# Two heads of four by DMA in the odd groups of the first attention layer, and the loads placed around them

## The edit

In the first layer (`a == 0`) units 2 and 6 of each odd group go by DMA too, eight units more, 24 instead of 16. The staging of the f16 parts gets a second buffer, used in turn, so a split waits for the transposes of the unit two before. Two more units of probabilities and one more split head of V get homes in memory that is free at the time. The loads of later weights and of adjacency rows are put behind an odd group's last transposes or among even groups, the load of `x_rows` goes from behind unit 8 to behind unit 4, and the stacking of the late Q from behind unit 8 to behind unit 14; GpSimd splits later weights in even groups only, and three of the later weights (`down` 1 to 3) are loaded and split in the second layer.

```diff
 def by_dma(a, u):
-    return u % 4 == 0 and (a != 1 or u // 8 % 2 == 1)
+    odd = u // 8 % 2 == 1
+    return (u % 4 == 0 and (a != 1 or odd)) or (a == 0 and odd and u % 4 == 2)
...
-FIRST_PIECES = {0: ("V", 2), 1: ("V", 3), 7: ("Q", 0), 11: ("Q", 1), 15: ("kw", 0)}
+FIRST_PIECES = {0: ("V", 2), 1: ("V", 3), 7: ("Q", 0), 11: ("Q", 1), 13: ("kw", 0)}
...
-LATE = ([("fc", 0)] + [("up", i) for i in range(4)] + [("down", i) for i in range(4)] + [("qkv1", i) for i in range(3)]
-        + [("qkv2", i) for i in range(3)])
+LATE = ([("fc", 0)] + [("up", i) for i in range(4)] + [("down", 0)] + [("qkv1", i) for i in range(3)]
+        + [("down", i) for i in range(1, 4)] + [("qkv2", i) for i in range(3)])
...
+    def staged_parts(a, u):
+        if a:
+            return [split_p[a][:, part] for part in range(2)]
+        return [split_first[(DMA_NTH[a, u] - 1) % 2][:, part] for part in range(2)]
...
-            LATE_BEHIND = {4: (0,), 8: (1, 2), 12: (3, 4), 20: (5,), 28: (6, 7), 36: (8,), 44: (9, 10), 52: (11,)}
-            for u in range(0, UNITS, 4):
-                sp_turn_unit(sp, 0, u)
+            LATE_BEHIND = {4: (0, 1), 16: (2, 3), 20: (4,), 32: (5,), 36: (6,), 48: (7,), 52: (8,), 62: (9,)}
+            for u in range(0, UNITS, 2):
+                if by_dma(0, u):
+                    sp_turn_unit(sp, 0, u)
                 if u == 0:
                     sp_load_adj(sp, 3)
-                if u == 8:
+                if u == 4:
+                    sp.dma_start(x_sb[:, :, :], t["x_rows"]).then_inc(x_in, 16)
+                if u == 14:
                     for g in range(2):
                         sp_stack_late_q(sp, g)
-                    sp.dma_start(x_sb[:, :, :], t["x_rows"]).then_inc(x_in, 16)
                 for i in LATE_BEHIND.get(u, ()):
                     sp_load_late(sp, i)
...
-                if u % 16 == 12:
+                if u % 16 == 14:
                     pair_done(0, u // 16)
...
             def split_unit(a, u):
-                before = [v for b, v in DMA_UNITS[:nth - 1] if b == a][-1:]
+                earlier = [v for b, v in DMA_UNITS[:nth - 1] if b == a]
+                before = earlier[-1:] if a else earlier[-2:-1]
                 pool.wait_ge(a_exp, exps_before[a] + u + 1)
+                if earlier:
+                    pool.wait_ge(p_split, nth - 1)
...
-            LATE_SPLIT = {2: (0,), 4: (1,), 6: (2, 3), 8: (4,), 10: (5, 6), 12: (7,), 14: (8,)}
-            for n in range(2 * GROUPS):
-                split_unit(0, 4 * n)
+            LATE_SPLIT = {4: (0,), 5: (1,), 8: (2,), 9: (3,), 12: (4,), 13: (5,)}
+            for u in range(0, UNITS, 2):
+                if by_dma(0, u):
+                    split_unit(0, u)
...
-            def weigh_parts(group, m, term):
+            def weigh_parts(a, group, m, term):
                 v_part, p_part = TERMS[term]
-                return pe.matmul(bank_o[0:HD, :], v_parts[:, v_part, m, group % 2, :],
-                                 pt_parts[:, group % 2, :, p_part, m, :].rearrange("p (n j) q -> p n j q", n=2)[:, :, 0, :],
-                                 start=(m == 0 and term == 0), stop=(m == NT - 1 and term == 2), skip_group_check=True)
+                for j in range(HG):
+                    if by_dma(a, 8 * group + j):
+                        last = pe.matmul(bank_o[32 * j:32 * j + 32, :], v_of_head(HG * (group % 2) + j)[:, v_part, m, :],
+                                         pt_parts[:, group % 2, :, p_part, m, :].rearrange("p (n j) q -> p n j q", n=2
+                                                                                           )[:, :, j, :],
+                                         start=(m == 0 and term == 0), stop=(m == NT - 1 and term == 2),
+                                         skip_group_check=True)
+                return last
```

More of the change, by code:

```diff
@@ L109, in dma_home, with slot_of, before_in_slot @@
 def dma_home(u):
-    return u // 4 % 2, u // 8 % 2
+    return u // 2 % 4, u // 8 % 2
+def slot_of(a, u):
+    if not by_dma(a, u):
+        return u % 4
+    return {0: 0, 4: 4, 2: 5, 6: 6}[u % 8]
+def before_in_slot(a, u):
+    return max((v for v in range(u) if slot_of(a, v) == slot_of(a, u)), default=None)
 def dma_count(a, u):
@@ L253 @@
 CHUNK = DC * D
-LATE = ([("fc", 0)] + [("up", i) for i in range(4)] + [("down", i) for i in range(4)] + [("qkv1", i) for i in range(3)]
-        + [("qkv2", i) for i in range(3)])
+LATE = ([("fc", 0)] + [("up", i) for i in range(4)] + [("down", 0)] + [("qkv1", i) for i in range(3)]
+        + [("down", i) for i in range(1, 4)] + [("qkv2", i) for i in range(3)])
+LATE_AT = {"fc": 0, "up": 1, "down": 5, "qkv1": 9, "qkv2": 12}
 LATE_SLOTS = 4
@@ L333, in graph_layers @@
     var_eps, rstd = small[:, 224:232], small[:, 232:240]
-    low_units = sb("low_units", [P, 8])
+    low_units = sb("low_units", [P, 12])
     v_parts = sb("v_parts", [P, 2, NT, 2, HD], F16)
@@ L338, in graph_layers @@
                for home in (w_o_both[:, :, :, :].rearrange("p a c n -> p (a c n)"), late_bytes, late_bytes)]
+    split_first = [split_p[0], w_qkv[0][:, 1:3].rearrange("p i s c n -> p (i s c n)").rearrange("p (s n) -> p s n", s=2)]
+    first_slots = rows[:, 1:9, :].rearrange("p r d -> p (r d)").rearrange("p (i n) -> p i n", i=2)
+    v_sixth = col_row[:, HALF:HALF + NT * HD].bitcast(F16).rearrange("p (s m x) -> p s m x", s=2, m=NT)
     pt_parts = flat.bitcast(F16).rearrange("p (b u s m q) -> p b u s m q", b=2, u=8, s=2, m=NT)
@@ L364, in graph_layers @@
     v_lift, p_hi, p_split, p_v = sem("v_lift"), sem("p_hi"), sem("p_split"), sem("p_v")
-    turned_in = [[[sem(f"turned_in{part}{n}{b}") for b in range(2)] for n in range(2)] for part in range(2)]
+    turned_in = [[[sem(f"turned_in{part}{n}{b}") for b in range(2)] for n in range(4)] for part in range(2)]
     y_out = sem("y_out")
@@ L382, in graph_layers @@
     pvs_before = [0, GROUPS + NT, 2 * GROUPS + NT]
+    V_SPLIT_BEFORE = [0, 4, 6, 8]
     def unit(u):
@@ L394, in probs_slot, with low_slot, lift_slot, v_of_head @@
     def probs_slot(a, u):
-        if u % 8 == 4:
+        slot = slot_of(a, u)
+        if slot < PROBS:
+            return probs[:, slot, :]
+        if slot == PROBS:
             return qkv_bytes[:, 0:N] if a == 0 else spare[:, :]
-        return probs[:, u % PROBS, :]
-    def low_slot(u):
-        at = u % PROBS if u % 8 != 4 else PROBS
-        return low_units[:, at:at + 1]
[L405 to L412, removed]
+        return first_slots[:, slot - PROBS - 1, :]
+    def low_slot(a, u):
+        return low_units[:, slot_of(a, u):slot_of(a, u) + 1]
+    def lift_slot(u):
+        at = 8 + u // 2 % 4
+        return low_units[:, at:at + 1]
+    def staged_parts(a, u):
+        if a:
+            return [split_p[a][:, part] for part in range(2)]
+        return [split_first[(DMA_NTH[a, u] - 1) % 2][:, part] for part in range(2)]
+    def v_of_head(h):
+        if h == 6:
+            return v_sixth
+        return v_parts[:, :, :, h // HG, :]
     def first_turned(a, u):
@@ L426, in sp_turn_unit @@
             sp.wait_ge(pe_turn, turn.filled((a, "V", V_PIECES - 1)))
+        elif (a, u) == (0, 14):
+            sp.wait_ge(pe_turn, turn.filled((0, "kw", 0)))
         elif u == 8:
@@ L432, in sp_turn_unit @@
             sp.wait_ge(split, DMA_NTH[a, u])
-            sp.dma_start_transpose(pt_parts[:, b, u % 8, part], split_p[a][:, part]).then_inc(turned_in[part][n][b], 16)
+            sp.dma_start_transpose(pt_parts[:, b, u % 8, part], staged_parts(a, u)[part]).then_inc(turned_in[part][n][b], 16)
     def gat_bank(n):
@@ L455, in sp_load_late @@
             sp.wait_ge(late_split, i - LATE_SLOTS + 1)
-        sp.dma_start(staged[:, i % LATE_SLOTS, :], t["w_late"][:, i, :]).then_inc(late_in[i % LATE_SLOTS], 16)
+        sp.dma_start(staged[:, i % LATE_SLOTS, :], t["w_late"][:, LATE_AT[LATE[i][0]] + LATE[i][1], :]).then_inc(late_in[i % LATE_SLOTS], 16)
     PART_ROWS = ((0, 0, 1), (0, 1, 0))
@@ L684, in pair_done @@
                     sp_load_adj(sp, STACK[a] * NT + 2 * q + 4 + i)
-            LATE_BEHIND = {4: (0,), 8: (1, 2), 12: (3, 4), 20: (5,), 28: (6, 7), 36: (8,), 44: (9, 10), 52: (11,)}
-            for u in range(0, UNITS, 4):
-                sp_turn_unit(sp, 0, u)
+            LATE_BEHIND = {4: (0, 1), 16: (2, 3), 20: (4,), 32: (5,), 36: (6,), 48: (7,), 52: (8,), 62: (9,)}
+            for u in range(0, UNITS, 2):
+                if by_dma(0, u):
+                    sp_turn_unit(sp, 0, u)
                 if u == 0:
                     sp_load_adj(sp, 3)
-                if u == 8:
+                if u == 4:
+                    sp.dma_start(x_sb[:, :, :], t["x_rows"]).then_inc(x_in, 16)
+                if u == 14:
                     for g in range(2):
                         sp_stack_late_q(sp, g)
-                    sp.dma_start(x_sb[:, :, :], t["x_rows"]).then_inc(x_in, 16)
                 for i in LATE_BEHIND.get(u, ()):
                     sp_load_late(sp, i)
```

(81 more changed lines are left out.)

## The computation

```python
def _L0_gnn_ref(x, adjacency, W_q, b_q, W_k, b_k, W_v, b_v, w_g, b_g):
    Q = (x @ W_q + b_q).reshape(B, N, H, hd)      # H = 8, hd = 32, N = 1024
    K, V = ...                                    # likewise
    scores = jnp.einsum('bihd,bjhd->bhij', Q, K) / jnp.sqrt(jnp.float32(hd))
    a, c = x @ w_g[:D], x @ w_g[D:]
    soul_bias = a[:, :, None] + c[:, None, :] + b_g
    scores = scores + (soul_bias + jnp.log(adjacency + EPS))[:, None, :, :]
    attn = jax.nn.softmax(scores, axis=-1)
    out = jnp.einsum('bhij,bjhd->bihd', attn, V).reshape(B, N, D)
    return out + x
```

## Baseline

| | before |
|---|---|
| median of 3 runs | 562.72 us |
| profiled execution | 561.14 us |
| its span on the slowest core, core 1 | 559.3 us |
| TensorE, VectorE, ScalarE, GpSimd busy | 92%, 84%, 76%, 54% |
| DMA transposes and other hardware queue traffic | 43.8% of 16 engines' span |
| attention of the first layer, first to last exponential (L1280) | from 28.5 us to about 146 us |

### Its profile

How to read it: one execution, slowest core, us unless ns; L and a number is a source line. 1 busy time by engine, 2 the same in 40 slices (tenths; PEclk the granted TensorE clock), 3 DMA queues, 4 the chain that set the end, 5 groups by cost and what they waited for, 6 DMA issues and landing times.

```text
span 559.3 us, 11656 instructions; the slowest of 8 cores (554.1 to 559.3 us)
## 1 busy us (share of the span) xinstructions
PE 515.5 (92%) x4378; PEld 348.9 (62%) x4378; DVE 468.0 (84%) x886; ACT 424.6 (76%) x734; POOL 303.7 (54%) x215
## 2 busy tenths in 40 slices
PE   7888999999998798989999999889999799999994
PEld 4456666666777684656767666545866466667662
DVE  4798999999669997898989999585348999899976
ACT  4488999998635546799999998585437999999970
POOL 5255366767754405998475804657033466674431
PEclk8998999999998999999999999999999999999998
DMA  6694977585504421716050414400018573643421
GB/s 200 187 194 113 273 124 166 120 185 99 134 1 141 150 77 57 207 28 125 15 131 9 84 71 55 150 3 2 2 57 206 76 152 77 147 73 65 77 59 75
DMA packets 102806, 58.24 MB, mean 104 GB/s; under 512 B 86720, under 2 KB 93632, under 8 KB 102624
## 3 DMA queue, kind: packets, MB, share of 16 engines
q1 hardware_dynamic: 102624, 57.45, 43.8%
q0 software_dynamic: 128, 0.07, 0.1%
HBM read 25.97 MB, written 1.05 MB: 48 GB/s over the span
## 4 chain that ended last, share of the span: by engine, by line
PE 59%; DVE 18%; ACT 13%; issue 6%; DMA 2%; SPq 0%; POOL 0%; DVEq 0%; POOLq 0%; ACTq 0%
PE bank_tr L958 18%; PE bank_sc L523 10%; PE bank_sc L949 9%; PE bank_o L1034 9%; DVE probs L1421 7%; ACT probs L1280 5%; PE bank_o L965 5%; PE bank_sc L1163 2%; DVE pt L625 2%; ACT pt L1244 2%; PE bank_tr L1073 2%; DVE pt L1478 2%; DVE pt L634 1%; DVE probs L1681 1%; DMA pt<-in_w_first 1%
## 5 line engine op out<-in xcount | busy, mean ns | idle before, releaser
L1421 DVE CUSTOM_DVE_ANT_0 probs<-bank_sc,ring_adj 128x1024 f32<-128x1024 f32 x168 | 203.1, 1216 | 2.7 <-PE bank_sc L949 2.1
L1280 ACT ACTIVATE probs<-probs,low_units 128x1024 f32<-128x1024 f32 x168 | 192.5, 1146 | 16.5 <-DVE low_units L1421 14.0
L958 PE MATMUL bank_tr<-ident,probs 128*128 128x128 f32 x1248 | 171.0, 278 | 16.4 <-ACT pt L1244 5.8
L958 PEld LDWEIGHTS bank_tr<-ident,probs 128*128 128x128 f32 x1248 | 141.2, 142 | 62.7 <-issue 21.1
L1478 DVE COPY pt<-bank_tr 128x512 f32<-128x512 f32 x152 | 104.5, 687 | 22.2 <-PE bank_tr L958 19.8
L949 PE MATMUL bank_sc<-k_cat,q_cat 96*128 96x512 f16 (+1 forms) x384 | 112.5, 383 | 7.8 <-DVE low_units L1421 5.1
L1244 ACT ACTIVATE pt<-bank_tr 128x512 f32<-128x512 f32 x168 | 97.6, 588 | 16.6 <-PE bank_tr L958 16.0
L1034 PE MATMUL bank_o<-pt,v_sb 128*32 128x256 f32 x1216 | 100.4, 384 | 0.0
L965 PE MATMUL bank_o<-pt,v_parts 128*32 128x256 f16 x480 | 65.0, 274 | 1.7 <-ACT pt L1244 1.7
L965 PEld LDWEIGHTS bank_o<-pt,v_parts 128*32 128x32 f16 x480 | 40.7, 96 | 31.9 <-issue 27.7
L949 PEld LDWEIGHTS bank_sc<-k_cat,q_cat 96*128 96x128 f16 (+1 forms) x384 | 34.5, 98 | 27.8 <-DVE low_units L1421 9.9
(11 more groups left out here) (140 smaller groups left out, 828.9 us busy)
## 6 DMA issues: line engine op xcount, KB each, us to landing
ring_adj<-in_adj SPq DMA_DIRECT2D x32, 512.0 KB, 4.8
q_cat<-pt SPq DMA_DIRECT2D x30, 128.0 KB, 2.9
staged<-in_w_late SPq DMA_DIRECT2D x15, 256.0 KB, 3.8
k_cat<-pt SPq DMA_DIRECT2D x18, 128.0 KB, 2.3
k_cat<-pt SPq DMA_DIRECT2D x9, 256.0 KB, 4.0
x_sb<-in_x_rows SPq DMA_DIRECT2D x1, 1024.0 KB, 7.0
rows<-in_rows SPq DMA_DIRECT2D x1, 896.0 KB, 6.5
pt<-in_w_first SPq DMA_DIRECT2D x3, 256.0 KB, 6.2
```

Of the source, the lines that this page charges most:

```text
L958: last = pe.transpose(bank_tr[:, turn.bank((*key, i)), q * P:(q + 1) * P], src[:, (4 * i + q) * P:(4 * i + q + 1) * P], ident[:, :])
L1280: act.activation(probs_slot(a, s), probs_slot(a, s), ACT.Exp, scale=-1.0, bias=lift_slot(s) if by_dma(a, s) else low_slot(s), accum_out=su ...
L1421: dve.tensor_tensor_reduce(probs_slot(a, u), bank_sc[:, 2 * (u % 2):2 * (u % 2) + 2, :], ring_adj[:, tile % 4, :], -1.0, BIG, ALU.add, ALU ...
```

## Forecast, written ahead of the run

TensorE, VectorE and ScalarE were taken to bound the first layer almost without gaps, VectorE's saving setting the gain. 562.7 - 4.3 + 1 = 559.4, with a few tenths more from shorter waits: 559.2 us, between 555 and 564.

## Measured

Run time went up by 1.0%.

The changed kernel is slower: 569.03 us median against 563.23 us for the kernel before on the same chip, a ratio of 1.0102 with a 95% interval of 1.0082 to 1.0122. The forecast was 559.2 us, in a range up to 564.

A forecast was written before the change was run, and what follows sets the result against it.

The forecast's parts named there:

- The gain: First layer: eight units moved to DMA each free 0.53 us of VectorE, the smallest saving; 8 x 0.53 = 4.3 us.
- The step that failed: First layer's odd groups: 6.5 us from exponential to use, so the last unit is ready about eight us before its product.
- The drain: Behind the first layer's last group, where nothing follows: last unit not expected in time, 1 us taken off the gain.
- The rival: First layer: transposes land in 7.3 us, not 3.3; odd groups wait 10 us in all; 568.5 us; chance of slower 0.19.

## Review

### Why the prediction was wrong

**The gain: right in size, in part by luck.** The forecast said that VectorE, ScalarE and TensorE all run nearly without gaps in the first layer, and that taking a 0.688 us VectorE copy (less 0.154 us for the lift) from eight units gives back 4.3 us. Over the six of eight steps between group ends that became shorter, the layer gained 5.3 us, 0.6 us of it there with the rest of the change alone. With a shorter low part in GpSimd's split of the extra units, group 6 ended 4.9 us earlier than before, again with 0.6 of it from the rest. But the sum leaves out the steps that lost, and it did not come evenly: the step to the end of group 6 alone gave 2.5 us where VectorE's copies of two units were to give 1.07. In that step TensorE had been the busiest before the change (11.48 of 12.40 us on core 0, VectorE 9.19), and the 1.06 us of TensorE per unit come closer to that step than VectorE's 0.53, which the forecast had set the whole gain by.

**The step that failed: "I expect the last unit to be in time within the layer, about eight us before its product".** The forecast set 6.5 us of split and transpose against eight us of time. In the kernel before, TensorE on core 0 did come to the product of group 5 some 8.5 us after the exponential of the same unit. Measured in the changed kernel, in group 5 of core 0: the last unit came 8.0 us after its exponential, and TensorE wanted it after 7.2 and waited 1.05 us. Both sides were off. The chain was longer by the queue: here the exponentials of the units by DMA come about every 3.0 us (the second and the fourth of the group start at 109.67 and 115.75 us), a split takes 3.5 us from start to start, and a residual addition of 0.73 us stands among them, so the fourth unit's split began 1.6 us behind its exponential. The forecast had added up 13 us of GpSimd per group and seen "nearly the whole group", and then priced the chain as if the queue were empty. And the time to spare was 1.3 us shorter than before the change. In group 3 of the same core the queue took 2.0 us, the second transpose landed 5.1 us after its issue instead of 3.3, right ahead of two adjacency loads of 512 KB in SyncE's queue, and TensorE waited 3.1 us.

**The drain was named, and sized at 1 us; its step grew by 6.7.** In the drain, behind the last exponentials, TensorE had work for only 3.9 us after the exponential of the last extra unit, while the chain took 8.0: it waited 4.06 to 4.38 us on all eight cores, and then ran its last products at a lower clock, 0.50 at first on core 0. The step from the end of group 6 to that of group 7 grew from 4.97 to 11.70 us. As group 6 ends 2.5 us sooner after group 5, the two last steps together lose 4.3 us. With the extra units in groups 1, 3 and 5 alone the layer ended 3.0 us earlier than with all four groups. On core 0 the splits of this group did not fall behind by their rate, as its exponentials came 3.4 to 3.8 us apart: the first one already started 1.2 us late, behind GpSimd's work of the even group, and the residual addition came on top. With that addition put behind the fourth split the wait stayed at 4.2 to 4.5 us; the even group's other work was not moved in any run.

**The rival's mechanism, and its time.** The forecast's way to a slower kernel had each odd group wait some 2.5 us because transposes land in 7.3 us, and came to 568.5 us; measured were 569.03. The waits are there: 0 in group 1, 2.0 to 3.1 us in group 3, about 1.05 in group 5 on seven cores, 4.1 to 4.4 in group 7. But the even group 2 waited too, 0.5 to 2.0 us on five cores, and the last transpose of group 7 landed in an ordinary 3.04 us on core 0: there the late start was the cause. Slow landings, 5.1 us, belong to the group whose transposes meet an adjacency load. So the rival had the waits and only part of their cause, and its time came out close by luck too, as 2.7 us of the loss in the trace are in the second layer, which it did not have.

**The main cause** is that eight more units went through a GpSimd split of 3.3 us each, one behind the other, and then through DMA transposes, so that on core 0 the last unit of groups 3, 5 and 7 was turned 10.5, 8.0 and 8.0 us after its exponential, and TensorE, which came to the products earlier, waited there. Two runs show it, and a third fits. With the extra units taken back and everything else of the change kept, the ratio to the kernel before is 1.0013 (0.9997 to 1.0030), against 1.0102 for the whole: 0.9 of 1.0% is theirs. With GpSimd's 2.14 us subtraction cut to 0.31 us for these eight units and the same transposes, 0.56% comes back, over half. With the last group spared, 0.36% comes back in the medians, though the intervals overlap.

**What the forecast did not look at: the second layer.** It ended 2.7 us further behind in the trace. The change without the extra units shows 2.35 us of it, so the cause is not the extra units. With GpSimd's three late weight splits put behind the last bias of the second layer, the loss fell to 1.2 us, so they are more than half of it; that kernel's time still was 1.0110 times that of the kernel before. In time, the change without the extra units is within 0.3% of the kernel before. How much of a microsecond or two the second layer really costs stays open.

**Half clock behind a wait.** In core 0's last group the granted clock was 1.00 before the wait, 0.50 in the 1.9 us behind it and 0.66 in the next 4.8:

```profile
140.00:148.00 8.00, 7.60 (x91) 5.62 (x91) 6.08 (x13) 6.80 (x13) 7.55 (x6) 1.00 1.00 151
148.00:152.70 4.70, 0.41 (x4) 0.17 (x2) 1.67 (x4) 1.08 (x2) 4.42 (x5) 0.82 0.75 134
152.70:154.60 1.90, 1.84 (x20) 1.01 (x20) 0.00 (x0) 0.00 (x0) 1.76 (x3) 0.50 0.71 150
154.60:159.40 4.80, 4.69 (x64) 3.15 (x62) 0.63 (x2) 0.02 (x1) 1.86 (x2) 0.66 0.72 265
```

These are windows of the changed kernel: stretch, us, busy time of TensorE, weight load, VectorE, ScalarE and GpSimd, then the granted TensorE clock, DMA share and GB/s. In the kernel before, core 0's last group ran at 1.00. Of the 6.8 us by which this core's last step grew, 4.35 are the wait; the other 2.4 are about what TensorE's busy time in the step grew by (4.89 to 7.34 us). That the slower clock took them is argued from this; no run separates the wait from the clock behind it. The Trainium skill, "TensorE: Matmul & The Clock Gate", section "HAM oscillation — how this bites in real kernels", describes matmuls that wait for DMA between bursts and start each burst throttled; the trace agrees, with 0.50 behind 4.35 us of waiting.

### What to carry to other kernels

When three engines share a bound and a change lifts work off all of them, it pays to price the engine that takes it over as a queue: its time per item against the rate at which items come in the burst, not its share of the stretch, and to add the waiting of the last item to the chain. That chain is then compared with how much other work the consumer has left, separately for the middle and for the drain, where little is left. Sparing the last group was not enough here: with the extra units in the first three odd groups alone the kernel still took 1.0066 times as long as before. A large load that follows the burst in the same queue can meet its last transfers; here, moving it only chose which group waited.

### What the runs showed of the hardware

- GpSimd's one-input copy of 128x1024 took 1.04 us and the two-input subtraction 2.14: the second is what makes a split slow. The Trainium skill, "GPSIMD Engine Reference", section "4.1 Engine selection", puts two-input work on GpSimd at about twice VectorE's time. Here a subtraction of 128x512 from f32 to f16 had a median of 1.16 us on GpSimd (the split of `w_up`) and 0.69 on VectorE (core 0 of the changed kernel), 1.7 times, so the measured ratio is somewhat smaller.
- Sixteen more DMA transposes added 16,896 packets under 512 B (86,720 to 103,616) and 4.2 MB of traffic (58.24 to 62.45 MB), some 250 bytes per packet. On core 0 from 140 to 147 us, where SyncE issued transposes alone, the DMA share was 0.99 while 144 GB/s were moved; with the loads at the start of the kernel before, a share of 1.01 went with 407 GB/s (core 0, 10 to 12 us).
- On core 0, TensorE's waits of 1.99 us in group 2 and 1.05 us in group 5 left the granted clock at 1.00 in their windows; the windows with the waits of 3.12 and 4.35 us had 0.91 and 0.71.
